# Recurrence products with 128 contraction rows, and attention products of two tiles parted to both ends of their slots

## The chip, the cores and the metric

The kernel runs on one core of a Trainium2 chip. The metric is the device time of one execution in microseconds. Three executions of the kernel before took 2118.14, 2124.49 and 2146.14 us, so the median is 2124.49 us. The changed kernel is compared with it on the same chip.

## The reference, cut to what matters

The model has three stages: a tower of four state-space layers over 32 sequences of 128 tokens with width 256, a delta-rule attention, and a layer of 16 experts of which each token takes two. The change touches the attention alone. It has 4 heads of width 64 and works on chunks of 32 tokens:

```
q = silu(conv(x Wq)); k = silu(conv(x Wk)); v = silu(conv(x Wv))     q, k scaled to length 1
attn = (I + strictly lower part of beta k k^T)^-1     within each chunk of 32 tokens
u = attn (beta v); w = attn (beta k)
for each chunk i:  u_new = u_i - w_i S
                   o_i   = q_i S + (lower part of q_i k_i^T) u_new
                   S     = S + k_i^T u_new
o = mix * o + (1 - mix) * v;  normalised per head;  x = x + o Wo
```

Since a sequence has only 128 tokens, that is 4 chunks, the kernel never forms S. It takes w_i S as the sum over all earlier chunks of (k k^T) u, and the whole output as one product of the masked q k^T (128 by 128) with u.

## The kernel before, in words

x lies in SBUF for the whole run. In the attention the 32 sequences form 8 groups of 4 (a sequence is also called a tile here, and a group holds 16 pairs of tile and head, index q). Two groups form a batch (b = 0 to 3). Each engine's program is written out by one loop over slots s; a batch takes 18 slots, and every piece of work is placed by its slot number relative to its batch. There is no planner: the order of the calls inside the slot loop is the order on the engine, and semaphores make the engines wait for each other.

For a group m the slots count from its own start (0 for the first group of a batch, 6 for the second):

- slots -1 to 4: the six projections of q, k and v (`projection`, L1331, 128x128 weights against 512 columns, six matmuls), then the taps of the convolution on VectorE (`taps`, L1079) and the activation on ScalarE (`gate_out`, L930).
- slots 4 and 5: `products(m, t)` (L1369) for the tiles t = 0, 1 and then 2, 3. Each makes k k^T and q k^T for 4 heads in the two PSUM banks X. ScalarE copies the first into g (`g_out`, L958) and VectorE masks the second into kq (`kq_out`, L1091). The next tile uses the same banks, so it waits for both.
- slot 6: v is transposed (L1380) and scaled (L1102).
- batch slots 12 to 17: VectorE inverts the 32 chunk systems (L1112 to L1178) into tt.
- batch slots 18 to 26, beside slots 0 to 8 of the next batch: the recurrence. For chunk n of a group, `earlier(m, n)` (L1392) multiplies g with the u of the chunks before, `residual` on VectorE (L1188) subtracts that from v into r, `solved(m, n)` (L1409) multiplies tt with r, and `u_out` on ScalarE (L975) copies the 32 rows of the result into u. The first group takes slots 0 to 3, the second 4 to 7. `outputs` (L1420) multiplies kq with all of u in slots 4 and 8, and `mixed` on VectorE (L1197) reads it.
- after that the squares, the norm, the transposes (L1430) and the last product (`out_product`, L1441).

Inside a slot TensorE does `outputs`, `earlier`, `projection`, `turn_tokens` (L1322), `sums` (L1351), `gates` (L1341), `solved`, `products`, `turn_v`, `turn_out` and `out_product`, in this order, as far as the slot has them. `turn_tokens` belongs to the next group and needs its layer norms, which VectorE makes in slots 1 and 2 (L1047, L1061) and ScalarE finishes in slot 3 (`normed`, L903); `tokens_low` (L1069) follows on VectorE in slot 4. It reads the banks X, as `products(m, 0)` writes them.

`earlier(m, n)` contracts over 32, 64 or 96 rows for n = 1, 2, 3, and `solved` over 32. Each of these products is 16 matmuls of 32 weight columns against 64 columns, in two halves j of 8. The trace has each fp32 matmul as two instructions, so 32 rows of it per product. Below E stands for one `earlier`, S for one `solved`, O for `outputs` and P for a `projection`.

The lines of the program that the change turns on:

```
last = pe.matmul(W[j][rows, ...], g[0:C * n, gi, q, rows], un[0:C * n, q, :], ...)          L1392
last = pe.matmul(W[j][rows, ...], tt[rows, gi * NQ + q, :], first if n == 0 else r[rows, q, :], ...)   L1409
```

Of the kernel before, what the change touches and what calls it, by code (L numbers as in the profile page):

```python
# [23 lines left out]
P = 128  # L24
# [640 lines left out]
def attention(nc, sems, x, ident, half, lnf_sb, wqkv, wbm, wo, conv, norm_w):  # L665
# [27 lines left out]
    with ExitStack() as ctx:  # L693
# [56 lines left out]
        r = sb("r", [P, NQ, HD])  # L750
        un = sb("u2", [P, NQ, HD])
# [10 lines left out]
        v_tr v_done bcm_done gcm_done acm_done ps_r scm_done tt_done ps1 r_done ps2 u_done o_done  # L762
# [20 lines left out]
        def _(pool):  # L783
# [62 lines left out]

            def out_rstd(m):
# [5 lines left out]

            pool.memset(heads[:], 0.0).then_inc(S["masks"], 1)
# [41 lines left out]
        def _(act):  # L896
# [72 lines left out]
            def u_out(m, n):  # L969

                rows = slice(C * n, C * n + C)
                for j in range(2):
                    act.wait_ge(S["ps2"], 8 * m + 2 * n + j + 1)
                    act.wait_ge(S["o_done"], 2 * m)
                    act.activation(un[rows, 8 * j:8 * j + 8, :], W[j][rows, :].rearrange("p (q d) -> p q d", q=8), ACT.Copy).then_inc(S["u_done"], 1)  # L975
# [18 lines left out]
            for s in range(FIRST, LAST):  # L994
                for p in range(NCH):
# [17 lines left out]
                if m is not None:  # L1013
                    sums_out(m)
                    g_out(m, 0)
                    g_out(m, 1)
                m = group_at(s, 5)
                if m is not None:
                    g_out(m, 2)
                    g_out(m, 3)  # L1020
# [18 lines left out]
        def _(dve):  # L1039
# [140 lines left out]
            def residual(m, n):  # L1180
# [3 lines left out]
                rows = slice(C * n, C * n + C)  # L1184
                for j in range(2):
                    q8 = slice(8 * j, 8 * j + 8)
                    dve.wait_ge(S["ps1"], 6 * m + 2 * (n - 1) + j + 1)
                    dve.tensor_tensor(r[rows, q8, :], vq[rows, q8, :], W[j][rows, :].rearrange("p (q d) -> p q d", q=8), ALU.subtract)\  # L1188
# [42 lines left out]
            for s in range(FIRST, LAST):  # L1231
# [9 lines left out]
                if m is not None:  # L1241
                    tokens_low(m)
                for p in range(NCH):
# [14 lines left out]
                m = group_at(s, 4)  # L1258
                if m is not None:
                    kq_out(m, 0)  # L1260
                    kq_out(m, 1)
                m = group_at(s, 5)
                if m is not None:
                    kq_out(m, 2)
                    kq_out(m, 3)
# [44 lines left out]
        def _(pe):  # L1310
# [73 lines left out]
            def earlier(m, n):  # L1384

                gi, rows = m % 2, slice(C * n, C * n + C)
                for j in range(2):
# [3 lines left out]
                    for q in range(8 * j, 8 * j + 8):  # L1391
                        last = pe.matmul(W[j][rows, (q % 8) * HD:(q % 8 + 1) * HD], g[0:C * n, gi, q, rows], un[0:C * n, q, :], start=True, stop=True)  # L1392
                    last.then_inc(S["ps1"], 1)

            def solved(m, n):
# [3 lines left out]
                for j in range(2):  # L1399
# [7 lines left out]
                    for q in range(8 * j, 8 * j + 8):  # L1407
                        first = v[rows, gi * GT + q // NHD, (q % NHD) * HD:(q % NHD + 1) * HD]
# [763 lines left out]
```

## Time and profile before

| | |
|---|---|
| median of three runs | 2124.49 us |
| the profiled execution | 2121.41 us, its span 2119.3 us |
| TensorE busy | 1688.9 us (80%), weight loads 1515.1 us |
| VectorE, ScalarE, GpSimd busy | 1268.5, 866.3, 561.1 us |
| mean granted clock of TensorE | 0.807 of 2.4 GHz |
| tower | 0 to 1038.5 us |
| attention | 1038.5 to 1818.4 us |
| experts | from there to the end |

The three stages are parted by barriers, so the times of a stage can be read apart from the others. The granted clock is 1.00 (2.4 GHz) or 0.50 (1.2 GHz) at any moment, and other values are means. A timeline merges neighbouring instructions of a kind: "3.62 ... x32" are 32 instructions that together lasted 3.62 us. With one instruction's own length taken off, the distance of two starts follows. PE are matmuls, DVE is VectorE, ACT is ScalarE and POOL is GpSimd.

### The profile page before, as it was taken

The page shows a single profiled execution, that of the slowest core. Times are in us where ns is not written, and L with a number is a line of the kernel's source. Part 1 is how long each engine was busy: PE and PEld are TensorE (multiplying, and loading weights), DVE is VectorE, ACT ScalarE, POOL GpSimd, SP SyncE. Part 2 cuts the span into 40 slices and gives each one's busy share as a digit, 9 for nine tenths or more (in the row PEclk, how much of TensorE's full clock was granted, in tenths as well). Part 3 has the DMA queues.
Part 4 walks back from the last instruction along what each step waited for, and adds up shares of the span by engine and source line. Part 5 has one row for each costly group of instructions (what it writes and reads, how often), then busy time and mean ns, then how long its engine had stood idle before and what let it go on. Part 6 is the DMA issues. An engine that isn't in the chain of part 4 may idle for free. (4 is left out here: it accounts for less than half of the span.)

```text
span 2119.3 us, 34000 instructions
## 1 busy us (share of the span) xinstructions
PE 1688.9 (80%) x11108; PEld 1515.1 (71%) x11108; DVE 1268.5 (60%) x2834; ACT 866.3 (41%) x1508; POOL 561.1 (26%) x624
## 2 busy tenths in 40 slices
PE   2699999999999999999573887398378748555991
PEld 2598889888888889888562776387367648554991
DVE  4466676667766676665356735854673562554775
ACT  2355565555555565554332333033223301332550
POOL 5412231222222222222112113021201301474551
PEclk8799999999999999999875566566557655556996
DMA  5200001000100000000000000000000000425557
GB/s 127 70 1 0 0 11 41 0 0 9 43 1 0 0 1 2 0 0 0 21 1 0 1 1 1 0 1 1 1 1 1 1 1 1 151 93 151 155 152 262
DMA packets 54934, 68.97 MB, mean 33 GB/s; under 512 B 10240, under 2 KB 47872, under 8 KB 54816
## 3 DMA queue, kind: packets, MB, share of 16 engines
q1 hardware_dynamic: 45216, 43.25, 6.8%
q0 software_dynamic: 8448, 23.15, 3.6%
q8 instruction: 67, 1.10, 0.2%
q10 hardware_dynamic: 1152, 1.06, 0.2%
q14 instruction: 51, 0.42, 0.1%
HBM read 42.05 MB, written 25.38 MB: 32 GB/s over the span
## 5 line engine op out<-in xcount | busy, mean ns | idle before, releaser
L599 PEld LDWEIGHTS ACC<-w_w,g_w 128*128 128x128 f32 x3072 | 389.5, 188 | 45.3 <-DVE g_w L457 19.2
L599 PE MATMUL ACC<-w_w,g_w 128*128 128x256 f32 x3072 | 405.5, 282 | 15.3 <-DVE g_w L457 14.9
L585 PE MATMUL MID<-h,w_w 128*128 128x512 f32 x1536 | 404.1, 398 | 11.5 <-DVE h L386 11.5
L311 ACT ACTIVATE g_w<-MID,col 128x512 fp32r<-128x512 f32 x256 | 176.4, 689 | 386.4 <-PE MID L585 379.3
L457 DVE TENSOR_TENSOR g_w<-gfull,g_w 128x512 fp32r<-128x512 f32 x256 | 179.7, 702 | 239.8 <-ACT gfull L312 239.6
L585 PEld LDWEIGHTS MID<-h,w_w 128*128 128x128 f32 x1536 | 270.4, 188 | 59.7 <-DVE h L386 12.2
L192 POOL TENSOR_SCALAR veps<-mv 128x4 f32<-128x4 f32 x64 | 24.5, 382 | 663.7 <-DVE mv L374 663.7
L312 ACT ACTIVATE gfull<-MID,col 128x512 f32<-128x512 f32 x256 | 174.5, 682 | 0.0
L1331 PE MATMUL bk<-a_w,qkv_w 128*128 128x512 f32 x288 | 123.1, 587 | 30.2 <-DVE a_w L1069 25.1
L206 POOL TENSOR_TENSOR x<-x,b_bc (+2 forms) x128 | 132.5, 1064 | 55.1 <-DVE hn L380 55.1
L386 DVE TENSOR_TENSOR h<-full,h 128x512 fp32r<-128x512 f32 x128 | 101.3, 791 | 54.9 <-ACT full L262 51.9
L1079 DVE SCALAR_TENSOR_TENSOR cv<-bk,cw,cv 128x508 f32<-128x508 f32 x144 | 106.4, 739 | 28.6 <-ACT cv L918 25.1
L261 ACT ACTIVATE h<-TR,col 128x512 fp32r<-128x512 f32 x128 | 100.0, 781 | 54.7 <-PE TR L545 45.0
L1331 PEld LDWEIGHTS bk<-a_w,qkv_w 128*128 128x128 f32 x288 | 78.3, 290 | 52.5 <-DVE a_w L1069 24.4
L567 PE MATMUL UY<-d_w,h 128*128 128x256 f32 x768 | 114.2, 285 | 0.0
L380 DVE TENSOR_SCALAR hn<-x,mv,rstd 128x256 f32 (+1 forms) x256 | 88.6, 408 | 33.8 <-POOL rstd L194 33.8
L567 PEld LDWEIGHTS UY<-d_w,h 128*128 128x128 f32 x768 | 102.5, 193 | 0.0
L262 ACT ACTIVATE full<-TR,col 128x512 f32<-128x512 f32 x128 | 100.2, 783 | 0.0
L930 ACT ACTIVATE qkv_t<-cv 128x512 f32<-128x512 f32 x48 | 30.2, 630 | 169.4 <-DVE cv L1079 169.2
L1721 POOL DMA_INDIRECT slot_out<-y,dest_i x80 | 76.9, 961 | 74.3 <-ACT y L1792 61.5
L545 PE MATMUL TR<-ident,hn 128*128 128x128 f32 x512 | 68.1, 277 | 34.5 <-DVE hn L380 34.5
L1392 PE MATMUL bk<-u,g 32*32 32x64 f32 (+2 forms) x768 | 81.9, 300 | 15.5 <-ACT u L975 15.5
(238 smaller groups left out, 3035.8 us busy)
## 6 DMA issues: line engine op xcount, KB each, us to landing
xs<-slots SPq DMA_DIRECT2D x80, 129.0 KB, 2.1
st_w<-w SPq DMA_DIRECT2D x8, 1024.0 KB, 7.8
ys<-slot_out SPq DMA_DIRECT2D x16, 512.0 KB, 6.9
gu_w<-wgu SPq DMA_DIRECT2D x16, 256.0 KB, 4.3
out<-x SPq DMA_DIRECT2D x8, 512.0 KB, 7.5
dn_w<-wd SPq DMA_DIRECT2D x16, 128.0 KB, 4.6
slot_out<-y,dest_i POOLq DMA_INDIRECT x80, 2.7
slots<-pad SPq DMA_DIRECT2D x9, 129.0 KB
```

The lines of the kernel that those rows point to most:

```text
L206: pool.tensor_tensor(xx, xx, b2_l, ALU.add).then_inc(b2_done, 1)
L261: act.activation(dst[:, HI, h, :], TR[h][:], ACT.Identity, scale=sc, bias=bi).then_inc(evac_done, 1)
L262: act.activation(full[:, h, :], TR[h][:], ACT.Identity, scale=sc, bias=bi).then_inc(evac_done, 1)
L311: act.activation(g_w[:, m, HI, :], MID[m][:], ACT.Gelu, bias=column(l, 8 + f)).then_inc(gelu_done, 1)
L312: act.activation(gfull[:, m, :], MID[m][:], ACT.Gelu, bias=column(l, 8 + f)).then_inc(gelu_done, 1)
L386: dve.tensor_tensor(dst[:, LO, h, :], full[:, h, :], dst[:, HI, h, :].bitcast(F32), ALU.subtract)\
L457: dve.tensor_tensor(g_w[:, m, LO, :], gfull[:, m, :], g_w[:, m, HI, :].bitcast(F32), ALU.subtract)\
L567: last_mm = pe.matmul(o, h1[:, a, h, tok], d_w[:, b, h, :], start=False, stop=(i == 5))
L585: last = pe.matmul(MID[m][:], w1_w[:, a, h, fs], h2[par][:, b, h, :], start=(i == 0), stop=(i == 5))
L599: last = pe.matmul(o, g_w[:, m, a, tok], w2_w[:, b, f, :], start=(f == 0 and i == 0 and t % 2 == 0), stop=(f == NF - 1 and i == 2), skip_g ...
L1079: dve.scalar_tensor_tensor(dst[:, :, k:P], src[:, :, 0:P - k], cw[:, c, 3 - k:4 - k], dst[:, :, k:P], ALU.mult, ALU.add)\
L1331: last = pe.matmul(CONV[p % 2][:], qkv_w[:, a, h, c * P:(c + 1) * P], a_w[m % 2][:, b, h, :], start=(i == 0), stop=(i == 5))
```

## The change

Five edits:

1. `earlier` contracts over all 128 rows of g and u, and `solved` for n = 1 to 3 over all 128 rows of tt and r. Rows that don't belong to the product are zero in u or r. `solved` for n = 0 keeps its 32 rows.
2. r becomes three buffers, one for each n, of which only the 32 rows of chunk n are ever written; the rest is cleared once at the start.
3. u becomes two buffers, for even and odd groups. GpSimd clears each after the outputs of its group (`clear_u`), and twice at the start.
4. `products(m, t)`, `g_out(m, t)` and `kq_out(m, t)` for t = 0 and 2 move to an earlier place in slots 4 and 5: on TensorE behind `outputs` and `earlier` and ahead of `projection`; on ScalarE to the head of the slot; on VectorE behind `tokens_low` and ahead of `taps`. Those for t = 1 and 3 stay at the end.
5. `residual` waits once more, for the product of the group before that read the same r; `u_out` waits for the cleared u instead of for the outputs.

```diff
-        r = sb("r", [P, NQ, HD])
-        un = sb("u2", [P, NQ, HD])
+        r = [sb(f"r{n}", [P, NQ, HD]) for n in range(1, NC)]
+        un = [sb(f"u{i}", [P, NQ, HD]) for i in range(2)]
...
+            def clear_u(m):
+
+                pool.wait_ge(S["o_done"], 2 * m + 2)
+                pool.memset(un[m % 2][:], 0.0).then_inc(S["u_zero"], 1)
...
+            for n in range(1, NC):
+                pool.memset(r[n - 1][:], 0.0).then_inc(S["rest_zero"], 1)
+            for i in range(2):
+                pool.memset(un[i][:], 0.0).then_inc(S["u_zero"], 1)
...
+                for gi in range(2):
+                    b = batch_at(s, SPAN + 5 + 4 * gi)
+                    if b is not None and 2 * b + gi + 2 < NG:
+                        clear_u(2 * b + gi)
...
-                    act.wait_ge(S["o_done"], 2 * m)
-                    act.activation(un[rows, 8 * j:8 * j + 8, :], ...
+                    act.wait_ge(S["u_zero"], m + 1 if m else 2)
+                    act.activation(un[m % 2][rows, 8 * j:8 * j + 8, :], ...
...
+                dve.wait_ge(S["rest_zero"], n)
+                if m >= 1:
+                    dve.wait_ge(S["ps2"], 8 * (m - 1) + 2 * n + 2)
...
-                        last = pe.matmul(..., g[0:C * n, gi, q, rows], un[0:C * n, q, :], start=True, stop=True)
+                        last = pe.matmul(..., g[:, gi, q, rows], un[m % 2][:, q, :], start=True, stop=True)
...
+                        if n == 0:
+                            last = pe.matmul(o, tt[rows, gi * NQ + q, :], first, start=True, stop=True)
+                        else:
+                            last = pe.matmul(o, tt[:, gi * NQ + q, :], r[n - 1][:, q, :], start=True, stop=True)
...
+                for i in range(2):
+                    m = group_at(s, 4 + i)
+                    if m is not None:
+                        products(m, 2 * i)
                 for p in range(NCH):
                     m = group_at(s, p - 1)
                     if m is not None:
...
-                m = group_at(s, 4)
-                if m is not None:
-                    products(m, 0)
-                    products(m, 1)
-                m = group_at(s, 5)
-                if m is not None:
-                    products(m, 2)
-                    products(m, 3)
+                for i in range(2):
+                    m = group_at(s, 4 + i)
+                    if m is not None:
+                        products(m, 2 * i + 1)
```

The last edit stands in the same form on ScalarE (`g_out`) and VectorE (`kq_out`).

**TensorE, slots 4 and 5 of a batch with a recurrence**, from the outputs of its first group to the second E of the other. Before (here an fp32 matmul is one instruction, and x8 at L1369 are the products of two tiles):

```order
L1420 MATMUL bk<-u,kq 128x64 x16
L1331 MATMUL bk<-a_w,qkv_w 128x512 x6
L1351 MATMUL bk<-heads,sq 128x2 x4
L1409 MATMUL bk<-v,tt 32x64 x16
L1369 MATMUL bk<-qkv_t 128x256 x8
L1392 MATMUL bk<-u,g 32x64 x16
L1331 MATMUL bk<-a_w,qkv_w 128x512 x6
L1341 MATMUL bk<-bm_w,a_w 128x8 x24
L1409 MATMUL bk<-r,tt 32x64 x16
L1369 MATMUL bk<-qkv_t 128x256 x8
L1392 MATMUL bk<-u,g 32x64 x16
```

Of the change:

```order
L1441 MATMUL bk<-u,kq 128x64 x16
L1387 MATMUL bk<-qkv_t 128x256 x4
L1349 MATMUL bk<-a_w,qkv_w 128x512 x6
L1369 MATMUL bk<-heads,sq 128x2 x4
L1429 MATMUL bk<-v,tt 32x64 x16
L1387 MATMUL bk<-qkv_t 128x256 x4
L1410 MATMUL bk<-u,g 32x64 x16
L1387 MATMUL bk<-qkv_t 128x256 x4
L1349 MATMUL bk<-a_w,qkv_w 128x512 x6
L1359 MATMUL bk<-bm_w,a_w 128x8 x24
L1431 MATMUL bk<-r,tt 32x64 x16
L1387 MATMUL bk<-qkv_t 128x256 x4
```

The products of one tile now stand directly behind O, and again directly behind the first E; both are ahead of the projection.

**VectorE, the same two slots** (cv is the convolution with its three taps, kq the masked q k^T with two instructions for a tile, a_w the low part of the tokens of the next group). Before:

```order
L1197 TENSOR_TENSOR om<-bk,mixq 128x512 x2
L1069 TENSOR_TENSOR a_w<-bk,a_w 128x512 x2
L1079 SCALAR_TENSOR_TENSOR cv<-bk,cw,cv 128x4x127
L1079 SCALAR_TENSOR_TENSOR cv<-bk,cw,cv 128x4x126
L1079 SCALAR_TENSOR_TENSOR cv<-bk,cw,cv 128x4x125
L1091 TENSOR_TENSOR kq<-bk,causal 128x2x128 x4
L1079 SCALAR_TENSOR_TENSOR cv<-bk,cw,cv 128x4x127
L1079 SCALAR_TENSOR_TENSOR cv<-bk,cw,cv 128x4x126
L1079 SCALAR_TENSOR_TENSOR cv<-bk,cw,cv 128x4x125
L1188 TENSOR_TENSOR r<-v,bk 32x512 x2
```

Of the change:

```order
L1215 TENSOR_TENSOR om<-bk,mixq 128x512 x2
L1084 TENSOR_TENSOR a_w<-bk,a_w 128x512 x2
L1106 TENSOR_TENSOR kq<-bk,causal 128x2x128 x2
L1094 SCALAR_TENSOR_TENSOR cv<-bk,cw,cv 128x4x127
L1094 SCALAR_TENSOR_TENSOR cv<-bk,cw,cv 128x4x126
L1094 SCALAR_TENSOR_TENSOR cv<-bk,cw,cv 128x4x125
L1106 TENSOR_TENSOR kq<-bk,causal 128x2x128 x4
L1094 SCALAR_TENSOR_TENSOR cv<-bk,cw,cv 128x4x127
L1094 SCALAR_TENSOR_TENSOR cv<-bk,cw,cv 128x4x126
L1094 SCALAR_TENSOR_TENSOR cv<-bk,cw,cv 128x4x125
L1206 TENSOR_TENSOR r<-v,bk 32x512 x2
```

The first masking now stands ahead of the taps of slot 4, and the third ahead of the taps of slot 5, so that the residual r of slot 5 comes behind it as well.

**TensorE, slots 10 and 11**, where the second group of the batch has its products and no recurrence runs. Before:

```order
L1331 MATMUL bk<-a_w,qkv_w 128x512 x6
L1351 MATMUL bk<-heads,sq 128x2 x4
L1369 MATMUL bk<-qkv_t 128x256 x8
L1441 MATMUL bk<-wo_w,ow 128x256 x12
L1369 MATMUL bk<-qkv_t 128x256 x8
L1441 MATMUL bk<-wo_w,ow 128x256 x12
L1380 MATMUL bk<-ident,qkv_t 128x128 x8
```

Of the change:

```order
L1387 MATMUL bk<-qkv_t 128x256 x4
L1349 MATMUL bk<-a_w,qkv_w 128x512 x6
L1369 MATMUL bk<-heads,sq 128x2 x4
L1387 MATMUL bk<-qkv_t 128x256 x4
L1462 MATMUL bk<-wo_w,ow 128x256 x12
L1387 MATMUL bk<-qkv_t 128x256 x8
L1462 MATMUL bk<-wo_w,ow 128x256 x12
L1398 MATMUL bk<-ident,qkv_t 128x128 x8
```

The first tile is moved ahead of the last projection and its sums. The third and fourth tiles stand side by side as before, since slot 11 has no projection; on TensorE they stay where they were. What changes for them is on the other engines: the copy and the masking of the third tile stand ahead of the activation and the taps of slot 11.

## Rows read from the trace of the kernel before

**Rows 1.** The page: the granted clock of TensorE in 40 slices of the span.

```profile
PEclk8799999999999999999875566566557655556996
```

**Rows 2.** Table by stage: stretch, length, busy time (instructions) by engine, PEclk, DMA.

```profile
1038.50:1183.40 144.90, 75.55 (x322) 61.19 (x323) 92.39 (x171) 44.26 (x84) 32.94 (x43) 0.61 0.03 8
1183.40:1375.00 191.60, 135.18 (x860) 118.40 (x859) 112.24 (x176) 50.28 (x94) 32.01 (x36) 0.61 0.00 1
...
1559.30:1727.60 168.30, 117.88 (x812) 103.33 (x812) 101.18 (x147) 46.20 (x87) 30.88 (x31) 0.62 0.00 1
1727.60:1790.90 63.30, 61.63 (x513) 59.73 (x514) 13.98 (x18) 10.36 (x17) 4.97 (x3) 0.50 0.00 1
```

**Rows 3.** Table by stage, the columns of rows 2: the batch from 1375.0, eight pieces.

```profile
1375.00:1412.30 37.30, 36.37 (x274) 33.37 (x274) 19.57 (x42) 14.58 (x26) 5.22 (x9) 0.55 0.01 2
1412.30:1426.20 13.90, 11.14 (x98) 9.46 (x95) 6.24 (x12) 3.73 (x10) 4.31 (x2) 0.86 0.00 1
1426.20:1445.80 19.60, 15.98 (x110) 13.34 (x110) 7.27 (x12) 4.62 (x10) 2.42 (x6) 0.59 0.00 0
1445.80:1462.70 16.90, 16.11 (x157) 13.99 (x157) 9.73 (x13) 8.46 (x16) 4.83 (x3) 0.79 0.01 2
1462.70:1469.20 6.50, 6.50 (x33) 6.50 (x34) 1.91 (x2) 0.58 (x1) 1.38 (x3) 0.55 0.00 0
1469.20:1480.60 11.40, 11.40 (x53) 9.80 (x52) 6.87 (x10) 5.11 (x9) 0.00 (x0) 0.66 0.00 0
1480.60:1506.40 25.80, 13.89 (x69) 11.15 (x68) 13.60 (x22) 8.42 (x18) 10.86 (x9) 0.67 0.00 1
1506.40:1559.30 52.90, 18.01 (x72) 15.63 (x72) 43.87 (x66) 4.64 (x8) 2.99 (x6) 0.54 0.00 0
```

**Rows 4.** Timeline, last groups: start, us, engine, line, operation, shapes, [idle before <-releaser].

```profile
1744.26 3.62 PE L1392 MATMUL bk<-u,g 96*32 96x64 f32 x32
...
1746.21 0.69 DVE L1188 TENSOR_TENSOR r<-v,bk 32x512 f32<-32x512 f32 x1 [4.70 <-PE bk L1392]
...
1747.81 3.62 PE L1409 MATMUL bk<-r,tt 32*32 32x64 f32 x32
...
1751.36 7.09 PE L1420 MATMUL bk<-u,kq 128*128 128x64 f32 x32
```

**Rows 5.** Timeline, slots 2 and 3 of the batch from 1375.0.

```profile
1394.51 2.93 PE L1331 MATMUL bk<-a_w,qkv_w 128*128 128x512 f32 x6
...
1395.34 1.67 DVE L1061 SCALAR_TENSOR_TENSOR x<-x,mv,lnf_sb 128x256 f32<-128x256 f32 x4
...
1398.63 1.41 DVE L1047 BATCH_NORM_STATS2 stats<-x 128x6 f32<-128x256 f32 x4
...
1400.48 2.30 DVE L1079 SCALAR_TENSOR_TENSOR cv<-bk,cw,cv 128x508 f32<-128x508 f32 x3
...
1404.33 2.06 ACT L903 ACTIVATE hn<-x,nmr,rstd 128x256 f32<-128x256 f32 x4
```

**Rows 6.** Timeline, three pieces of TensorE at the clock of 2.4 GHz.

```profile
1412.34 3.79 PE L1420 MATMUL bk<-u,kq 128*128 128x64 f32 x32
...
1456.21 1.97 PE L1392 MATMUL bk<-u,g 96*32 96x64 f32 x32 [0.62 <-ACT u L975]
...
1458.11 1.66 PE L1331 MATMUL bk<-a_w,qkv_w 128*128 128x512 f32 x6
```

**Rows 7.** Timeline, products of two tiles at the end of slot 4.

```profile
1420.21 1.13 PE L1369 MATMUL bk<-qkv_t 64*128 64x256 f32 x8
...
1421.61 0.66 ACT L958 ACTIVATE g<-bk 128x256 f32<-128x256 f32 x2
...
1422.03 0.76 DVE L1091 TENSOR_TENSOR kq<-bk,causal 128x256 f32<-128x256 f32 x2 [1.77 <-ACT g L958]
...
1422.93 2.08 PE L1369 MATMUL bk<-qkv_t 64*128 64x256 f32 x8 [1.59 <-DVE kq L1091]
```

**Rows 8.** Groups by line, GpSimd: line, operation, count, busy, mean ns.

```profile
L856 POOL MEMSET tcm<- 128x1024 f32 x1 | 1.0, 957 | 0.0
```

More of the change, by code:

```diff
@@ L994, in _ @@
             for s in range(FIRST, LAST):
+                for i in range(2):
+                    m = group_at(s, 4 + i)
+                    if m is not None:
+                        g_out(m, 2 * i)
                 for p in range(NCH):
@@ L1242, in _ @@
                     tokens_low(m)
+                for i in range(2):
+                    m = group_at(s, 4 + i)
+                    if m is not None:
+                        kq_out(m, 2 * i)
                 for p in range(NCH):
@@ L1257, in _ @@
                         add_v(2 * b + gi)
-                m = group_at(s, 4)
-                if m is not None:
[L1260 to L1265, printed above, removed]
+                for i in range(2):
+                    m = group_at(s, 4 + i)
+                    if m is not None:
+                        kq_out(m, 2 * i + 1)
                 m = group_at(s, 6)
@@ L1391, in earlier @@
                     for q in range(8 * j, 8 * j + 8):
-                        last = pe.matmul(W[j][rows, (q % 8) * HD:(q % 8 + 1) * HD], g[0:C * n, gi, q, rows], un[0:C * n, q, :], start=True, stop=True)
+                        last = pe.matmul(W[j][rows, (q % 8) * HD:(q % 8 + 1) * HD], g[:, gi, q, rows], un[m % 2][:, q, :], start=True, stop=True)
                     last.then_inc(S["ps1"], 1)
@@ L1407, in solved @@
                     for q in range(8 * j, 8 * j + 8):
-                        first = v[rows, gi * GT + q // NHD, (q % NHD) * HD:(q % NHD + 1) * HD]
-                        last = pe.matmul(W[j][rows, (q % 8) * HD:(q % 8 + 1) * HD], tt[rows, gi * NQ + q, :], first if n == 0 else r[rows, q, :],
-                                         start=True, stop=True)
+                        o = W[j][rows, (q % 8) * HD:(q % 8 + 1) * HD]
+                        if n == 0:
+                            first = v[rows, gi * GT + q // NHD, (q % NHD) * HD:(q % NHD + 1) * HD]
+                            last = pe.matmul(o, tt[rows, gi * NQ + q, :], first, start=True, stop=True)
+                        else:
+                            last = pe.matmul(o, tt[:, gi * NQ + q, :], r[n - 1][:, q, :], start=True, stop=True)
                     last.then_inc(S["ps2"], 1)
@@ L1419, in outputs @@
                     for q in range(8 * j, 8 * j + 8):
-                        last = pe.matmul(W[j][:, (q % 8) * HD:(q % 8 + 1) * HD], kq[:, gi, q, :], un[:, q, :], start=True, stop=True)
+                        last = pe.matmul(W[j][:, (q % 8) * HD:(q % 8 + 1) * HD], kq[:, gi, q, :], un[m % 2][:, q, :], start=True, stop=True)
                     last.then_inc(S["o_done"], 1)
@@ L1455, in _ @@
                         earlier(2 * b + k // NC, k % NC)
+                for i in range(2):
+                    m = group_at(s, 4 + i)
+                    if m is not None:
+                        products(m, 2 * i)
                 for p in range(NCH):
```

18 lines of the change are left out of this document (7 added, 11 removed).

## The prediction

> **What bounds the kernel now.** I read the clock first. The page's row [rows 1] shows 9 tenths through the tower, and 5 to 7 tenths from the slice at 1060 us to the one at 1800 us: the attention. There the table by stage [rows 2] gives a clock of 0.61 or 0.62 of 2.4 GHz for the batches and 0.50 for the recurrence of the last two groups, although TensorE is busy 61.63 of its 63.30 us. The table of one batch [rows 3] then shows where TensorE is the bound. In its first piece (slots 0 to 3) it is busy 36.37 of 37.30 us at a clock of 0.55. Slots 6 and 7 and the outputs behind them (fourth and fifth piece) are nearly full as well. In slots 10 and 11 (seventh piece) it is busy only 13.89 of 25.80, and the eighth, the inversion, belongs to VectorE with 43.87 of 52.90. So a faster clock is worth something in the first six pieces and the tail, parting the products in slots 5, 10 and 11, and neither in the inversion.
>
> **The price of one matmul.** At 1.2 GHz, E with 96 rows takes 3.62 us for 32 instructions and S with 32 rows the same 3.62 [rows 4]. Less one instruction's length of about 0.31, that is 107 ns from start to start. The number of rows contracted over doesn't show in it. O has the same 64 columns, but 128 weight columns instead of 32, and needs 7.09 us, about 215 ns each [rows 4]. So I take weight columns to set the pace, and 128 rows to cost what 96 cost: 107 ns, bounded above by 215. At 2.4 GHz E takes 1.97 us, or 56 ns each, P 1.66 (2.93 at 1.2 GHz), O 3.79 [rows 4 to 6]. No instructions are added on TensorE, so by themselves the zero rows cost nothing. Their worth is in the clock.
>
> **What the clock does.** Two traits of the rows matter. In the tail, E and S with 32 to 96 rows and 32 columns follow each other without a gap for 63 us, and the clock stays at 1.2 GHz [rows 2, 4]. In the tower, products with 128 rows and as little gap have 2.4 GHz [rows 1]. In between, E with 96 rows beside P stays at 2.4 GHz (fourth piece, [rows 3, 6]), but behind the next S, which has 32 rows, O falls back (fifth piece, 0.55). It looks as if idle rows of the array counted as idleness. Rows and columns are both few in E and S, and no single row parts the two. I choose rows, because 96 rows and 32 rows of the same 32 columns behave differently here. The Trainium skill ("TensorE: Matmul & The Clock Gate", "What's actually happening") says that the clock follows how busy the engine has recently been. By that alone the tail would have run at 2.4 GHz and zero rows would change nothing. The trace disagrees, with 97% busy at 0.50; what such a rule would leave of the gain is the first rival.
>
> **The sum, piece by piece [rows 3].** Now and then:
> - Slots 0 to 3, 37.3 us. S of n = 0 keeps 32 rows and stays slow, and so does the first E, so the first 8 us or so stay. With 2.4 GHz a slot of E, P, sums and S needs about 1.9 + 1.6 + 0.9 + 1.9 = 6.3 us against 11.4. VectorE then becomes late: behind the residual of slot 2 it has two passes of the norm (2 x 1.67), statistics (1.41 + 0.4) and the taps of slot 3 (2.30), and ScalarE needs 2.06 for hn, which TensorE waits for in slot 3 [rows 5]. From the start of the norm to the end of hn that is 11.1 us, whatever TensorE does. I get 4.5 to the first E, 8.2 for slot 1 (E 3.5, P 2.0 half at each clock, sums 0.9, S 1.8), 6.2 for slot 2 and 14 for slot 3, together 33, the last with a wait of some 4 us after which the clock falls and has to rise again. Gain 4.4.
> - Slot 4, 13.9 us. The products of tile 0 now stand right behind O, but their bank is read by `tokens_low`, which on VectorE comes behind `mixed`: 0.25 + 0.69 + 1.3, some 2.2 us of standing still that lay beside P and S before. Against it goes the wait of 1.59 us for tile 1 [rows 7], now beside P, sums and S. With a clock that can fall in the wait, I count a loss of 1.2.
> - Slot 5, 19.6 us. The pair at its end, about 5.5 us, becomes one tile (2.1 or 1.1 us), and u, which stands behind g on ScalarE, comes some 3.5 us earlier (the wait of 1.59 and the 2.08 of the second tile, [rows 7]). The residual now waits for g and kq of tile 2 and for the taps, about 1 us longer than P and the gates cover. A faster E and S give about as much. Gain 3.2.
> - Slots 6 and 7, 16.9 us. E gains 1.6 and P some; the diagonal copies on ScalarE and the taps on VectorE hold the rest. Gain 1.8.
> - Outputs of the second group, 6.5 us: at 2.4 GHz 3.79. Gain 2.6.
> - Slots 8 and 9, 11.4 us at 0.66: here taps and activation follow each other with P off the path. Gain 2.8.
> - Slots 10 and 11, 25.8 us. In each slot the copy of its first tile no longer stands behind taps (2.30) and activation. Bounds: nothing, if the chain of taps and the copies of the other tile takes it back, and 11.9 us, all the idle time. I take two passes of the taps with a little: 5.2.
> - Inversion, 52.9 us: nothing.
>
> That is 18.8 us for a batch and 56 for three [rows 2, 3].
>
> The tail, 63.3 us [rows 2]: now 3.55 us for each E or S. At 2.4 GHz the other engine's turn sets the pace. A half of E takes 0.9, the residual starts 0.24 later, lasts 0.69 [rows 4], and S starts 0.05 behind, 1.9 us in all. Fourteen products in two groups, of which five run before the clock has risen (about 3.3), the rest at 1.9, two O of 3.8 and 3 us between give 5 x 3.3 + 9 x 1.9 + 7.6 + 3 = 44. Gain 19, or 22 if the second group starts fast.
>
> The first part, 144.9 us, has no recurrence. Parting the products gives nothing there that I can count, as the taps stand behind the copies instead of ahead of them. New are five clears on GpSimd of 128x1024, 0.957 us each [rows 8], ahead of its first norm, for which everything waits: 4.8 us lost. The six later clears stand behind work that GpSimd has long done; what covers them is its idle time, since it is busy 2.42 of 19.6 and none of 11.4 us in the pieces where they lie (slots 5 and 9, third and sixth piece of [rows 3]); without that cover each would cost 0.96. The added waits of `residual` and `u_out` are for things a batch old: nothing.
>
> Sum: -56 - 19 + 4.8 = -70 or -71. The profiled execution took 2121.4 us, 2.1 more than its span; the median of the three runs is 3 us higher. So I forecast 2050 us.
>
> **Rivals.**
> - *The clock doesn't rise*, because columns or array cells count and E and S use 32 columns, or because only busy time counts and something else holds it down. For it: nothing in the trace parts rows from cells. The rule of the skill's page named above ends here as well. Then only the parting acts: slot 4 loses 0.8, slot 5 gains 3.4, slots 10 and 11 gain 5.2, 7.8 for a batch, 23 for three, less 4.8: 2103 us. Chance 0.14.
> - *The clock rises and stays*, and the wait in slot 3 is short. Then slots 0 to 3 gain 8, slot 4 gains 1, slot 5 gains 6, and the rest as above or a little more: 27 for a batch, the tail 22, in all -81 - 22 + 5 = -98: 2023 us. Against it: VectorE's 11.1 us in slots 2 and 3. Chance 0.11.
> - *Slower: the 128-row product pays as O does.* If a weight load over all rows with its 32 columns took the pace of O, 215 ns at 1.2 GHz, and left the array half idle as O does, the clock would not rise either. The 384 instructions of a batch that change (192 of E, 192 of S with n = 1 to 3) would take 82 us instead of at most 41, on a path where TensorE is nearly full, and as much more in the tail: 4 x 41 - 18 = +146: 2267 us. It decides from about 119 ns per instruction, where 1536 x 12 ns have eaten the 18 us of the parting. Against it: 32, 64 and 96 rows cost the same. Chance 0.04.
> - Anything else 0.03; my forecast keeps 0.68, with a range of its own from 2028 to 2080, from the bounds of slots 10 and 11 and the two fates of the clock in slots 3 and 4.
>
> **How the numbers follow.** A measurement of this kernel tells 2% from no change, that is 2082 us. The forecast with nearly all of its chance and the second rival lie below: 0.77 faster. The first rival and a sliver of the forecast are within: 0.18. Slower 0.05. The range takes in the second rival and the better half of the first, 2016 to 2100.
>
> **What would show it.** In the changed profile: E and S in slots 1 to 3 at 56 ns, and a clock above 0.8 in that piece; the tail near 44 us and at 0.8 or more; O of the second group at 3.8 us; a wait of about 2 us behind O for a_w; TensorE idle some 4 us ahead of the token transposes of slot 3; the inversion still about 53 us; the first norm on GpSimd 4.8 us later. A tail that still shows 0.50 proves the first rival, E at over 119 ns the third. The forecast is wrong as well if VectorE's order, not TensorE, already set the first piece: then the tail alone gains.

## The result, and the profile of the changed kernel

The changed kernel takes 2055.2 us (median of four runs, 2051.84 to 2056.01) against 2123.47 us for four runs of the kernel before (2118.14 to 2146.14). The ratio is 0.9695, with a 95% interval of [0.9668, 0.9722]: 68 us or 3.1% faster. The profiled execution took 2051.84 us, its span 2050.0, and the mean granted clock rose from 0.807 to 0.852. The forecast was 2050 us. The time, its side and its range held. Slot 4, slots 5 to 7, slots 8 and 9 and the first part of the attention had the wrong size in its sum, and the inversion, which it gave to VectorE alone, hides a wait of 8 us for TensorE in each of two batches.

The clock row of the page, to be held against [rows 1]:

```profile
PEclk9799999999999999999977568667857957557996
```

The attention lies from the slice at 1060 us to the one at 1720 us. Its 5s and 6s are now mixed with 7s, 8s and 9s. The table by stage of the changed kernel, with the columns of rows 2 (stretch, length, busy time of PE, PEld, DVE, ACT and POOL with counts, clock, DMA), first the five parts of the attention, then the pieces of the second batch, to be held against [rows 2, 3]:

```profile
1039.70:1186.80 147.10, 72.16 (x324) 57.25 (x325) 95.54 (x173) 44.11 (x84) 37.41 (x48) 0.62 0.03 8
1186.80:1357.90 171.10, 112.62 (x857) 98.83 (x858) 108.63 (x174) 49.94 (x94) 33.93 (x38) 0.72 0.00 1
1357.90:1526.00 168.10, 109.28 (x856) 95.67 (x856) 108.57 (x174) 49.95 (x94) 33.93 (x38) 0.73 0.00 1
1526.00:1680.80 154.80, 100.20 (x812) 87.69 (x812) 100.83 (x147) 46.00 (x87) 32.80 (x33) 0.74 0.00 1
1680.80:1724.10 43.30, 40.82 (x512) 39.46 (x513) 15.67 (x18) 10.36 (x17) 4.96 (x3) 0.82 0.01 2
...
1357.90:1390.20 32.30, 27.51 (x275) 25.61 (x275) 19.45 (x42) 14.70 (x26) 5.23 (x9) 0.76 0.01 1
1390.20:1409.60 19.40, 16.13 (x96) 13.74 (x95) 6.23 (x11) 3.73 (x10) 4.26 (x3) 0.59 0.00 1
1409.60:1423.70 14.10, 11.79 (x110) 10.43 (x110) 7.21 (x12) 4.51 (x10) 3.42 (x6) 0.88 0.00 1
1423.70:1437.40 13.70, 12.69 (x157) 11.27 (x157) 9.82 (x13) 8.46 (x15) 4.92 (x3) 1.00 0.01 2
1437.40:1440.90 3.50, 3.50 (x34) 3.50 (x32) 1.82 (x2) 0.59 (x1) 1.29 (x3) 1.00 0.00 0
1440.90:1450.40 9.50, 6.06 (x39) 5.02 (x38) 6.39 (x9) 3.16 (x5) 0.95 (x1) 1.00 0.00 0
1450.40:1473.10 22.70, 13.15 (x82) 10.22 (x82) 13.76 (x23) 10.16 (x21) 10.86 (x9) 0.88 0.00 1
1473.10:1525.90 52.80, 18.44 (x72) 15.88 (x72) 43.79 (x66) 4.64 (x8) 2.99 (x6) 0.53 0.00 0
```

One pair of pieces can't be held against [rows 3] singly. The cut between slots 8 and 9 (11.40 us there, 9.50 here) and slots 10 and 11 (25.80 and 22.70) is the first product of slot 10, and the change moved that product ahead of the projection of its slot. So the projection lies in the earlier piece before and in the later one now.

I cut the attention at the same instructions in both traces: its start, the first S of each batch, and the end of the last O. Then the 69 us between the two spans (2119.3 and 2050.0) are parted as follows:

| stretch | before | after | measured | forecast |
|---|---|---|---|---|
| before the attention | 1038.5 | 1039.7 | +1.2 | 0 |
| attention start to the first S | 148.2 | 147.1 | -1.1 | +4.8 |
| three batches | 188.4 + 184.3 + 168.3 | 171.1 + 168.2 + 154.8 | -46.9 | -56 |
| tail | 62.8 | 43.2 | -19.6 | -19 |
| behind it | 328.8 | 326.0 | -2.8 | 0 |

The timeline of TensorE in the changed kernel, first slot 3 and the head of slot 4 of the second batch, then the tail (start, us, engine, line, operation, shapes, idle before with its releaser):

```profile
1383.23 1.97 PE L1340 MATMUL bk<-ident,hn 128*128 128x128 f32 x8 [3.89 <-ACT hn L916]
...
1386.62 3.62 PE L1431 MATMUL bk<-r,tt 128*32 128x64 f32 x32
1390.17 7.09 PE L1441 MATMUL bk<-u,kq 128*128 128x64 f32 x32
1399.33 2.08 PE L1387 MATMUL bk<-qkv_t 64*128 64x256 f32 x8 [2.07 <-DVE a_w L1084]
...
1684.36 3.62 PE L1410 MATMUL bk<-u,g 128*32 128x64 f32 x32
1687.77 2.73 PE L1431 MATMUL bk<-r,tt 128*32 128x64 f32 x32
1690.28 1.98 PE L1410 MATMUL bk<-u,g 128*32 128x64 f32 x32
...
1702.53 3.13 PE L1429 MATMUL bk<-v,tt 32*32 32x64 f32 x32 [0.88 <-DVE om L1215]
1705.59 3.62 PE L1410 MATMUL bk<-u,g 128*32 128x64 f32 x32
1709.00 2.37 PE L1431 MATMUL bk<-r,tt 128*32 128x64 f32 x32
```

In the tail the row at 1684.36 still runs at 1.2 GHz, and with its 128 rows it takes the same 3.62 us that 96 took [rows 4]. The S behind it takes 2.73, so the clock rises within it, and from 1690.28 to the end of the group E and S take 1.97. The second group begins with a wait of 0.88 us and an S of 32 rows, is slow again, and rises again within its second product of 128 rows (2.37 us). In slot 3 the clock falls. TensorE waits 3.89 us for hn, the transposes and the S behind it run at the lower level, and O, which had been fast before [rows 6], now takes 7.09 us and then waits 2.07 for a_w.

Here are VectorE and GpSimd of the changed kernel, in the stage's first microseconds and from slot 10 to the inversion of the second batch:

```profile
1039.75 2.73 POOL L860 MEMSET r<- 128x1024 f32 x3 [32.41 <-POOLq L2146]
...
1460.90 2.90 POOL L857 TENSOR_TENSOR ors<-osse,half 128x16 f32<-128x16 f32 x1
...
1465.31 5.44 POOL L818 TENSOR_TENSOR rs<-sse,half 128x32 f32<-128x32 f32 x1
...
1471.26 1.29 DVE L1117 TENSOR_TENSOR v<-bk,inv 128x512 f32<-128x512 f32 x2 [4.93 <-POOL inv L824]
...
1502.69 0.69 DVE L1241 TENSOR_TENSOR x<-x,bk 128x512 f32<-128x512 f32 x1 [8.07 <-PE bk L1462]
```

Two waits stand here that the prediction did not have: 4.93 us of VectorE for GpSimd's power functions (2.90 and 5.44 us, one behind the other), and 8.07 us in the midst of the inversion for the last product of the attention's output. The second is in the kernel before as well. Its timeline of VectorE, inversion of the batch from 1375.0:

```profile
1535.99 0.69 DVE L1223 TENSOR_TENSOR x<-x,bk 128x512 f32<-128x512 f32 x1 [8.10 <-PE bk L1441]
```

### The profile page after: what moved, and what is told of

Its sections match the earlier page's. It is cut to its first block and busy times, and to the rows that moved or that the text cites. A ratio compares the mean times of both kernels' runs of the same rounds, so it can differ in the third digit from the quotient of the medians.

```text
span 2050.0 us, 34035 instructions
## 1 busy us (share of the span) xinstructions
PE 1604.8 (78%) x11108; PEld 1438.1 (70%) x11108; DVE 1269.2 (62%) x2834; ACT 865.4 (42%) x1508; POOL 571.2 (28%) x635
## 5 line engine op out<-in xcount | busy, mean ns | idle before, releaser
L1349 PE MATMUL bk<-a_w,qkv_w 128*128 128x512 f32 x288 | 100.8, 498 | 30.0 <-DVE a_w L1084 25.1
L1349 PEld LDWEIGHTS bk<-a_w,qkv_w 128*128 128x128 f32 x288 | 64.4, 239 | 53.3 <-DVE a_w L1084 24.4
L1340 PE MATMUL bk<-ident,hn 128*128 128x128 f32 x64 | 15.4, 422 | 107.7 <-ACT hn L916 107.7
L368 DVE BATCH_NORM_STATS2 stats<-x 128x6 f32 (+1 forms) x256 | 89.7, 413 | 6.1 <-DVE x L452 5.1
```

Source lines behind the costliest of these rows:

```text
L1349: last = pe.matmul(CONV[p % 2][:], qkv_w[:, a, h, c * P:(c + 1) * P], a_w[m % 2][:, b, h, :], start=(i == 0), stop=(i == 5))
```

## The experiments

The twelve kernels ran in three sets, and beside each set the kernel before on the same chip; its medians there were 2132.91, 2133.96 and 2131.91 us. Ratios are to it.

### The rows alone, the parting alone

`e1_rows_only` is the changed kernel with the order of TensorE, ScalarE and VectorE in slots 4 and 5 put back:

```diff
-                        products(m, 2 * i)          (ahead of projection)
-                        products(m, 2 * i + 1)      (at the end)
+                    products(m, 0); products(m, 1)  (at the end, slot 4)
+                    products(m, 2); products(m, 3)  (at the end, slot 5)
```

> All edits but the parting: products(m, 0) to (m, 3) with their copies and masks are back at the ends of slots 4 and 5. Theory A (contraction rows raise the clock, and that is most of the gain): the recurrence of the last two groups stays at 43 us with a clock near 0.8, slots 0 to 3 of a batch near 32 us; what is lost is what the parting gave: about 5 us in the first batch and 3 to 5 us in each of three batches, so 2070 us (2062 to 2080). Rival B (the parting gave most of it): over 2095 us. If the products behind O no longer stand still for the tokens, O's clock doesn't matter and slot 4 is some 3 us shorter than in the changed kernel.

`e2_part_only` is the kernel before with that order and nothing else.

> The parting alone: 32, 64 and 96 rows as in the kernel before, one r, one u, no clears. Theory A: the tail keeps its 63 us and 0.50 of the clock; the first batch is 5 us shorter than before, and 4 us more as there are no clears; each of three batches gains 4 to 6 us, less in slots 10 and 11 than the 5.2 us of the prediction because GpSimd's chain for the scales holds slot 12: 2123 - 9 - 15 = 2099 us (2092 to 2110). Rival B: below 2075 us.

The rows alone took 2055.16 us, ratio 0.9655 [0.9575, 0.9735]. The parting alone took 2111.22 us, ratio 0.9921 [0.9881, 0.9962]. So most of the gain is the rows', although the rows alone came out below the 2062 to 2080 us expected of them. The tail of the rows alone takes 43.2 us at a clock of 0.83. The first rival had priced the parting at 23 us without the clears, and it gave 22. But it did not give them where it was priced: its batches are 184.0, 183.9 and 164.9 us (8 us less in all), and 6.6 us come from the first part (141.6 instead of 148.2), which has no recurrence. In its second batch slot 4 lost 5.4 us (19.3 for 13.9), where the rival had counted 0.8. The tail of the parting alone is unchanged, at the lower level throughout (table by stage):

```profile
1711.10:1774.00 62.90, 61.29 (x512) 59.36 (x513) 13.98 (x18) 10.35 (x17) 4.96 (x3) 0.50 0.00 1
```

### Is it rows, or cells of the array?

This was the step that no row of before could settle. `e3_64x64` gives each product twice the columns and half the rows, so that as many cells hold a weight as with 128 rows and 32 columns:

```diff
-  pe.matmul(W[j][rows, ...], g[:, gi, q, rows], un[m % 2][:, q, :], ...)
+  pe.matmul(W[j][big, ...], g[0:64, gi, q, big], un[m % 2][0:64, q, :], ...)      big: 64 columns
```

S is changed in the same way. The kernel leaves out what the upper 64 rows would add. `e4_96rows` keeps the 32 columns and takes 96 rows in both, and leaves out the last 32.

> The changed kernel, but E and S (n = 1 to 3) contract over 64 rows and load 64 weight columns, so that they use as many cells of the array (4096) as 128 rows with 32 columns; it leaves out the contributions of the other rows, and writes rows that nobody reads. Theory A (rows count): the clock stays at 0.50 in the tail, which takes about 63 us again, and the whole is near 2100 us. Rival C (cells of the array count): as the changed kernel, tail 43 us at about 0.8. Rival D (only idle columns or busy time count): C's numbers or better. Start to start stays 107 ns at 1.2 GHz in all of them.

> The changed kernel with 96 contraction rows instead of 128 in every E and S of n = 1 to 3 (it leaves out the last chunk's part of the sums). Theory A says that rows count, but not where the step lies: either the tail is at 43 to 46 us and 0.75 or more of the clock, or at 63 us and 0.50; a value between, as 50 to 57 us, would say that the clock rises in some stretches only. Rival E (full use of all 128 rows is what counts, any less is not enough): 63 us.

`e3_64x64` took 2095.87 us (one run). Its tail, by stage and then in the timeline:

```profile
1702.60:1765.80 63.20, 62.01 (x512) 61.09 (x513) 13.98 (x18) 10.36 (x17) 4.96 (x3) 0.50 0.00 1
```

```profile
1716.02 3.62 PE L1434 MATMUL bk<-r,tt 64*64 64x64 f32 x32
```

`e4_96rows` took 2073.43 us (one run). Its tail in the same two views:

```profile
1698.70:1743.40 44.70, 42.21 (x512) 40.99 (x513) 15.67 (x18) 10.35 (x17) 4.96 (x3) 0.79 0.01 2
```

```profile
1708.14 1.97 PE L1410 MATMUL bk<-u,g 96*32 96x64 f32 x32
```

A product of 64 rows and 64 columns fills 4096 cells and stays at 0.50 for 63 us. One of 96 rows and 32 columns fills 3072 and rises. So in this tail it is the rows in use, not the cells and not the busy time (98% and 94%). The clear rows of u and r count although they hold zeros: with their weights multiplied by nothing but zero, the clock rises all the same. The first rival falls, for its reasons as well as for its time. In the batches, where projections of 128 rows stand between the products, `e3_64x64` took 177.7, 177.6 and 168.0 us: between the parting alone and the changed kernel twice, and above both in the third. So it is the tail that parts the two readings, and not the batches. In the batches 96 rows gave less than 128 (175.6, 173.5 and 162.3 us against 171.1, 168.2 and 154.8), though it is one run, and the scatter of a batch shown below makes the size uncertain. The 64-column products kept the pace of 3.6 us for 32, so doubling the columns from 32 to 64 did not slow them; O, with 128 columns, takes 7.09 [rows 4].

The Trainium skill ("TensorE: Matmul & The Clock Gate", "What's actually happening") lets the clock follow how busy the engine has recently been. By that rule alone, with busy as the profile counts it, the clock would have risen in the 63.2 us at 98% busy too. The measurement decides: in this kernel the same instruction count at the same pace raises it with 96 rows and not with 64.

### Both kernels again, side by side

Since the changed kernel and the rows alone came out equal on different chips, they ran once more on one chip, in five rounds.

> The changed kernel itself, beside the kernel without the parting and two variants on the same chip. All theories: 2050 to 2060 us. Its pieces of a batch: slots 0 to 3 32 us, slot 4 18 to 20, slot 5 14 to 16, slots 6 and 7 14 to 15.

> All edits but the parting, again, for the ratio of the two on one chip. If the parting is worth something beside the zero rows (5 us in the first batch, 3 to 5 us in each other), it is 10 to 20 us (0.5 to 1%) slower than the changed kernel. If the parting is given back (the wait for the tokens behind O, GpSimd's chain in slots 11 and 12), the two agree within 5 us.

The changed kernel took 2051.13 us (2048.3 to 2055.78), ratio 0.9649 [0.9604, 0.9694]. The rows alone took 2067.23 us (2057.93 to 2075.51), ratio 0.9727 [0.9675, 0.978]. So on top of the rows the parting is worth 16 us on this chip. In the two traces 12 us of difference lie in the first part (146.1 against 158.1), and nearly none in the batches (170.9, 168.1, 154.8 against 170.8, 170.7, 154.0). Of the 12 some is scatter: the rows alone had 153.9 us there in `e1_rows_only`. With the parting and the clears the first part took 144.6 to 151.3 us in four traces, so that it gains there is shown, and how much only as some 9 us. Within the second batch the parting gains in slot 5 (14.1 against 15.3), in slots 6 to 9 (28.5 against 30.1) and in slots 10 and 11 (20.9 against 25.0), and gives most of it back in slot 4 (19.4 against 13.8). The last two are cut at an instruction of VectorE that the change doesn't move; it is shown in the part on the prediction.

How much of slot 4 is the order and how much the clock, the two traces of the rows alone show, which are the same program. In `e1_rows_only`, timeline of TensorE, end of slot 3:

```profile
1392.72 3.62 PE L1429 MATMUL bk<-r,tt 128*32 128x64 f32 x32
1396.27 7.09 PE L1439 MATMUL bk<-u,kq 128*128 128x64 f32 x32
```

In `e9_rows_only_again`, the same two:

```profile
1394.58 3.49 PE L1429 MATMUL bk<-r,tt 128*32 128x64 f32 x32
1398.01 3.79 PE L1439 MATMUL bk<-u,kq 128*128 128x64 f32 x32
```

In the second S is 0.13 us shorter, so the clock had risen just before its end, and O ran at the higher level; in the first all of O ran at the lower. Slot 4 takes 18.4 us in the one and 13.8 in the other. Both had waited 3.9 us for hn just before. So behind the wait a small shift decides whether O costs 3.3 us more. The second batch of this program took 177.5 us in one execution and 170.7 in the other, and slot 4 is 4.6 us of the difference, slot 5 another 2.2. The first part differs as well between executions, 144.6 us in `e3_64x64`, 147.1 in the changed kernel and 151.3 in `e4_96rows`, whose programs are the same there; what moved it stays open. The Trainium skill, in the section named above, also says that a kernel can come to the higher clock at different points from run to run. These traces agree, with 3.79 and 7.09 us for the same O.

### What holds slots 10 and 11

`e5_scales_first` lets GpSimd compute the scales of q and k (`inv`, the 5.44 us) ahead of the norm of the outputs (`ors`, the 2.90 us), and a slot earlier:

```diff
-                    ...out_rstd(2 * b + gi)
-                m = group_at(s, 5)
+                m = group_at(s, 4)
                 ...scales(m)
+                    ...out_rstd(2 * b + gi)
```

> The changed kernel with one move on GpSimd: the scales of a group (5.44 us for one power) go ahead of the norm of the outputs, and a slot earlier. In the changed kernel the scaled v of slot 12 waited 4.93 us for them. If that chain is what holds slots 10 to 12, these pieces go from 22.7 to about 18.5 us and the whole gains 3 x 4 = 12 us or a little more (first batch has no norm of outputs ahead). If taps and copies hold them as well, it gains 0 to 3 us.

It took 2049.36 us, ratio 0.9632 [0.957, 0.9694], within 2 us of the changed kernel. The piece from the products to the inversion took 23.9 us, not less than the 22.7 of the changed kernel. VectorE's timeline shows where the wait went:

```profile
1465.72 1.23 DVE L1232 TENSOR_TENSOR om<-om,ors 128x1024 f32<-128x1024 f32 x1 [4.62 <-POOL ors L857]
...
1468.98 1.45 DVE L1117 TENSOR_TENSOR v<-bk,inv 128x512 f32<-128x512 f32 x2 [0.77 <-PE bk L1398]
```

The scaling of v no longer waits for GpSimd, but the scaling of the outputs, ahead of it on VectorE, does, for nearly as long (4.62 us). The time is the one that was expected if taps and copies held the slots, but what holds them is the chain on GpSimd.

### The token transposes behind the outputs

The wait of 3.89 us in slot 3 costs what it lasts, and then the clock. `e6_tokens_later` takes `turn_tokens` out of slot 3 and puts it behind the outputs of slot 4, with ScalarE's two parts moved accordingly, so that hn has a slot more:

```diff
-                m = group_at(s, -3)       (PE, behind projection)
-                if m is not None:
-                    turn_tokens(m)
+                m = group_at(s, -2)       (PE, behind outputs)
+                if m is not None:
+                    turn_tokens(m)
```

> The changed kernel with the token transposes of slot 3 moved behind the outputs of slot 4, and hn and the high part behind u on ScalarE. Theory A: the wait of 3.9 us in slot 3 and the fall of the clock behind it cost 7 to 8 us in slots 0 to 3 and 3 us in the outputs; without them slots 0 to 3 take 25 to 26 us, O 3.5 us, and slot 4 is at most 4 us longer for the tokens: 5 to 9 us gained in a batch, 15 to 27 us in all. Rival: VectorE's norm, statistics and taps hold the residual of slot 3 anyway; then the gain is below 3 us a batch.

It took 2004.61 us, ratio 0.9415 [0.9347, 0.9484], 46 us below the changed kernel in the same set (2051.13), and 1998.37 us, ratio 0.9375 [0.9336, 0.9414], in the next set. From its table by stage, slots 0 to 3 and slot 4 of the second batch, and the inversion:

```profile
1341.60:1367.30 25.70, 24.22 (x267) 22.47 (x267) 19.46 (x42) 11.64 (x21) 5.22 (x9) 0.82 0.01 2
1367.30:1381.30 14.00, 11.13 (x103) 9.77 (x103) 6.32 (x11) 6.89 (x16) 2.64 (x3) 1.00 0.01 1
...
1449.50:1494.30 44.80, 19.35 (x73) 16.34 (x74) 43.86 (x66) 4.64 (x8) 5.50 (x6) 0.54 0.00 0
```

Slots 0 to 3 fall from 32.30 to 25.70 us, slot 4 from 19.40 to 14.00 (O is fast again), and the inversion, whose own work is the same, from 52.80 to 44.80. VectorE's timeline there has this row in place of the one with 8.07 us of waiting:

```profile
1318.25 0.65 DVE L1243 TENSOR_TENSOR x<-x,bk 128x512 f32<-128x512 f32 x1
```

In slot 15 `turn_tokens` of the first group of the next batch stood on TensorE ahead of `out_product`. It waited for hn, the product waited behind it, and VectorE waited for the product between two steps of the inversion. The 15 to 27 us expected of this step had left the inversion out, and had counted slot 4 as up to 4 us longer, where it became 5.4 us shorter.

### Is that wait in the kernel before as well?

> The kernel before, with neither the 128 rows nor the parting, but with the token transposes of the next group in slot 4 behind the outputs instead of in slot 3. Theory (the last product of a group stood behind the transposes, which waited for hn, and the inversion waited for its result 8 us in each batch, in the kernel before too): the inversion falls from 52.9 to about 45 us, slots 0 to 3 stay at 37 since TensorE is full there at the low clock, together 3 x 8 = 24 us, near 2108 us, ratio 0.989. Rival (the time of the inversion is VectorE's own, and it was the clock or the parting that made that step pay): the inversion stays at 52 to 53 us and the total within 5 us of the kernel before.

`e13_before_tokens_later` took 2118.21 us, ratio 0.9947 [0.9916, 0.9978]. The inversion fell as the theory says, to 44.9 us from 52.9 in two batches; the third has no tokens behind it and took 36.9 us before and now, so the 3 x 8 of the expectation should have read 2 x 8 = 16. Of these the total kept a part only. The table by stage of the second batch, slots 0 to 3, slot 4, slot 5, slots 6 and 7:

```profile
1362.40:1396.30 33.90, 32.97 (x267) 30.11 (x267) 19.59 (x42) 11.63 (x20) 5.22 (x9) 0.59 0.01 2
1396.30:1413.70 17.40, 14.93 (x104) 13.39 (x102) 6.40 (x12) 6.97 (x16) 4.46 (x2) 0.73 0.00 1
1413.70:1436.30 22.60, 19.02 (x110) 16.39 (x110) 7.26 (x13) 4.61 (x10) 2.26 (x6) 0.50 0.00 0
1436.30:1457.60 21.30, 21.25 (x156) 18.79 (x156) 11.08 (x13) 8.49 (x15) 6.20 (x5) 0.55 0.01 2
```

Against [rows 3] slots 0 to 3 gained 3.4 us, but slot 4 lost 3.5, slot 5 lost 3.0 and slots 6 and 7 lost 4.4, the last with TensorE full and a clock of 0.55 instead of 0.79. The third batch took 175.2 us instead of 168.3. With E and S of few rows the clock is low wherever they lie close, and here it rose in other places than before and for less time. So the hidden wait was in both kernels, and taking it away pays in full only once the rows hold the clock up: the inversion gives 16 us in either, but the whole step 46 us with the rows and 14 without.

### The clears, and the chain of GpSimd once more

`e10_tokens_clears` is the kernel with the tokens moved and the five first clears moved from the head of GpSimd's program to its slot 7, `e11_tokens_later_again` the one without that step on the same chip. `e12_all_scaled_later` adds to the former the order of `e5_scales_first`, and VectorE's scaling of the outputs behind the masking of the last tile.

> The kernel with the token transposes behind the outputs, and besides the five first clears of r and u no longer at the head of GpSimd's program but in slot 7 of the first batch, long before the recurrence reads them. Theory (the clears delay the first norm): hn of the attention starts some 4 us earlier (12.5 instead of 16.5 us behind the stage's start), and since everything in the first slots waits for it, the first part and the total are 4 to 5 us shorter than those of the kernel without this step on the same chip. Rival (given back by the slots behind, whose clock and waits shift): the first norm is earlier all the same, but the total is within 2 us.

> The kernel with the token transposes behind the outputs, once more on the chip of this call: 2000 to 2010 us, with batches of 152, 152 and 145 us, slots 0 to 3 at 25 to 26 us and the inversion at 45. It is the measure for the two kernels built on it.

> The kernel with tokens and clears moved, and besides GpSimd's scales a slot earlier and VectorE's scaling of the outputs (om, which waits for GpSimd's norm factors) behind the masking of the last products instead of ahead of it. Theory (in slots 8 to 11 a wait of 4 to 5 us for GpSimd's pow chain lies ahead of v_scaled, and moved to om it still stood ahead of the masking): products to the start of the inversion fall from 23 or 24 us to 19, some 4 us for each of three batches, so 10 to 12 us less than without this step. Rival (the wait only moves on, to the squares, the norm or the transposes behind): that piece stays within 1 us and the total within 3 us of the kernel with tokens and clears alone.

With the clears moved: 1996.7 us (1992.16 to 2000.63), ratio 0.9362 [0.9325, 0.9399]. Without: 1998.37 us (1995.15 to 2008.31). The first hn, ScalarE's timeline, in the kernel without the move (its attention starts at 1038.0) and with it (1036.4):

```profile
1054.47 2.07 ACT L916 ACTIVATE hn<-x,nmr,rstd 128x256 f32<-128x256 f32 x4 [6.89 <-POOL nmr L802]
```

```profile
1048.86 2.07 ACT L917 ACTIVATE hn<-x,nmr,rstd 128x256 f32<-128x256 f32 x4 [3.00 <-issue]
```

It comes 16.5 us behind the start in the one and 12.5 in the other, so the clears do delay it by 4.0 us. But the first part ends only 2.2 us earlier (148.3 against 150.5), and the medians differ by 1.7 us, less than either scatters. The rival holds here: the slots behind give part of the delay back, and whether anything is left of it in the time, these runs do not show.

`e12_all_scaled_later` took 1999.88 us, ratio 0.938 [0.9334, 0.9427]: no gain, and again its rival is right for the total. Its products to the inversion took 22.1 us in the second batch instead of 23.3. In its timeline the scaling of the outputs, now behind the products of the last tile, still waits for GpSimd's second power function:

```profile
1430.78 2.89 POOL L857 TENSOR_TENSOR ors<-osse,half 128x16 f32<-128x16 f32 x1
...
1433.70 1.23 DVE L1235 TENSOR_TENSOR om<-om,ors 128x1024 f32<-128x1024 f32 x1 [2.89 <-POOL ors L857]
```

The two functions (5.44 and 2.90 us) need 8.3 us in series, whichever comes first. What would shorten the piece is a shorter chain on GpSimd, or one of the two on another engine; that was not tried.

## Why the prediction came out as it did

- **The mechanism was right.** Rows in use, not busy time and not cells, raise the clock; this was chosen between two readings of the trace, and `e3_64x64` and `e4_96rows` show that the choice was sound. The price of one 128-row product was right as well: 3.62 us at the lower level and 1.97 at the higher. So the third rival, which needed 119 ns for an instruction, falls with 107 and 56.
- **The tail was right**, 43.2 us for a forecast of 44, with six slow or half slow products, three in each group, where five were counted. In `e10_tokens_clears` and `e11_tokens_later_again` it even took 39.5 and 39.6.
- **Slots 0 to 3 were right**: 32.3 us for 33, with the wait for hn of 3.89 us in slot 3 for some 4. Their clock of 0.76 is a little under the 0.8 that the prediction asked for.
- **Slot 4 was mis-sized**: a loss of 1.2 in the prediction's sum, 5.5 measured (13.9 to 19.4). The stall for a_w had its 2.07 us. What was missing is O, whose 3.79 us became 7.09, since S behind the wait for hn ran at the lower level and O after it. The prediction said that the clock falls in that wait, and left the consequence out of the next piece.
- **Slot 5 was mis-sized the other way**: 5.5 gained instead of 3.2, slots 6 and 7 3.2 instead of 1.8. The clock is 0.88 and 1.00 there, higher than it was counted.
- **Slots 8 and 9 were mis-sized, slots 10 and 11 were nearly right.** Together they gained 5.0 us for 2.8 + 5.2. To part them, I take an instruction of VectorE that has the same place in both kernels, the second `ow` (the weighted outputs), ahead of the first masking of slot 10, and the first transpose of the inversion. Its timeline before, then of the change:

```profile
1480.58 0.75 DVE L1218 SCALAR_TENSOR_TENSOR ow<-bk,nw,ow 128x512 fp32r<-128x512 f32 x1 [1.39 <-ACT ow L985]
...
1506.41 0.20 DVE L1109 STREAM_TRANSPOSE bcm<-bp 128x32 f32<-128x32 f32 x1
```

```profile
1452.23 0.75 DVE L1236 SCALAR_TENSOR_TENSOR ow<-bk,nw,ow 128x512 fp32r<-128x512 f32 x1 [1.38 <-ACT ow L998]
...
1473.12 0.20 DVE L1124 STREAM_TRANSPOSE bcm<-bp 128x32 f32<-128x32 f32 x1
```

From one to the other it was 25.8 us and is 20.9: 4.9 gained for 5.2, and 5.2 in `e2_part_only` (20.6). The slots before it, from the second `mixed` on VectorE (1469.26 and 1441.21) to that `ow`, went from 11.3 to 11.0 us, where the sum had 2.8 of gain. It expected to gain as P leaves the path there, but VectorE goes through the same chain at the same pace in both. In slots 10 and 11 a wait of 4.93 us for GpSimd's chain now ends the piece, which the sum did not have, and neither `e5_scales_first` nor `e12_all_scaled_later` took it away.
- **The inversion came out as forecast, 52.8 us, but for a wrong reason.** The prediction gave it to VectorE with 43.87 of 52.90 us busy, and did not ask what ended the other 9. Eight of them were one wait for TensorE, which `e6_tokens_later` and `e13_before_tokens_later` took away.
- **The first part was mis-sized**: +4.8 in the sum, -1.1 measured. The clears cost their 4.1 us at the first hn (behind the start, 12.4 us before and 16.5 after), and perhaps more at its end: the rows alone, with the clears and without the parting, took 153.9 and 158.1 us for 148.2 before. But parting was counted at nothing there, and `e2_part_only` shows 6.6 us for it. My reading is that a wait between two tiles, such as the 1.59 us of [rows 7], lies beside a projection there as well, and that TensorE, standing still less, loses the clock less often; no run parts the two.

The misses of the batches, +9 us, and of the parts around them, -8, nearly cancel. That the time came out within 5 us of the forecast owes something to that; the mechanism and the tail do not.

The second rival asked for a short wait in slot 3. It did not come about with this change, but `e6_tokens_later` made it come about and went beyond its 2023 us.

## What to carry to other kernels

Where a stage full of small matmuls runs at half clock although TensorE is busy, see how many contraction rows they use, and fill the rest with zeros if the operands can be kept clear: it cost no time for a product here. Look in each order for an instruction that waits long and has another's product behind it; here one such wait stood in a stage that seemed to belong to another engine. And carry a fallen clock into the next piece of the sum: what followed a wait of some 4 us cost up to nearly twice its fast time here (O 7.09 us for 3.79).

## What was not expected of the hardware

- 96 rows by 32 columns raise the clock (0.79 in the tail) and 64 by 64 do not (0.50), at the same 107 ns for an instruction at the lower level.
- Rows that hold zeros in the moving operand count: S has 32 rows of data among its 128, and the clock rises with them (1.97 us in the tail for 3.62).
- The same program, at the same place, ran O at 7.09 us in one execution and at 3.79 in another, 13.8 or 18.4 us for the slot. So one profile of a piece whose clock is neither 0.5 nor 1.0 says little about a few us: the same program had 144.6 and 151.3 us in the first part, and 170.7 and 177.5 in a batch.
- GpSimd's power function took 5.44 us for 128x32 elements and 2.90 for 128x16: it grows with the elements, and in series the two set the end of slots 10 and 11.
